# Masks of 64 partitions in place of 128, and their early copies in halves

### Which function is being tuned?

```python
q = split_heads(layernorm(x) @ Wq.T + bq)        # x: 16 x 512 x 256, 16 heads of 16
k, v = split_heads(ctx @ Wk.T + bk), split_heads(ctx @ Wv.T + bv)   # ctx: 16 x 64 x 256
scores = einsum('bhqd,bhkd->bhqk', q * scale, k)
scores = scores + ((1.0 - mask) * -10000.0)[:, None]                # mask: 16 x 512 x 64
x = x + tanh(g_xattn) * (softmax(scores) @ v, heads joined)
x = x + tanh(g_ffn) * ffn(layernorm(x))          # ffn: relu(x Wi + lora of the top expert) Wo
```

### What does the change do?

The mask tiles bt, bm and bh have 64 partitions instead of 128, and the host no longer sends the mask twice, so each transfer moves half the bytes. ACT's one bh operation (128x512, both early units) and its bT operation (64x512, both early units, upper half) become four of 64x256: for each early unit one into bh and one into the upper half of bT. The matmuls for the maxima take their upper operand from bT. Each unit's copies stand ahead of that unit's queries in ACT's list. The later masks' copies are as many as before and read the lower 64 partitions. GpSimd's lower half of bT for both early units waits for all four copies.

```diff
--- before.py
+++ after.py
@@ -89,7 +89,7 @@
         gb_c = packed[:, C_GB:C_GB + E]
         wi_raw = sb("wi_raw", [P, KT, F])
         lb_raw = sb("lb_raw", [P, F])
-        bt, bm = sb("bt", [P, U * T]), sb("bm", [P, U * T])
+        bt, bm = sb("bt", [SK, U * T]), sb("bm", [SK, U * T])
 
         wq = sb("wq", [P, 2, KT, D], F32R)
         wi = sb("wi", [P, 2, KT, F], F32R)
@@ -97,7 +97,7 @@
         lbh, loraB = sb("lbh", [P, F], F32R), sb("loraB", [P, F], F32R)
         gc = sb("gc", [P, KT, GW])
         gA = sb("gA", [P, KT, 2, GW], F32R)
-        bT, bh = sb("bT", [P, U * T], F32R), sb("bh", [P, PARTS * T], F32R)
+        bT, bh = sb("bT", [P, U * T], F32R), sb("bh", [SK, PARTS * T], F32R)
 
         kh, kl = sb("kh", [P, KT, NB, SK], F32R), sb("kl", [P, KT, NB, SK], F32R)
         km, kml = sb("km", [P, NB, KT, HT // 2, SK], F32R), sb("kml", [P, NB, KT, 2, SK], F32R)
@@ -145,7 +145,8 @@
 
         const_done, heads_done, lows_done, clear_done, ident_done, both_done, hot_done, warm_done = (
             sem(n) for n in ("const_done", "heads_done", "lows_done", "clear_done", "ident_done", "both_done", "hot_done", "warm_done"))
-        bt_done, bh_done, bT_hi, bT_lo = sem("bt_done"), sem("bh_done"), sem("bT_hi"), sem("bT_lo")
+        bt_done, bT_hi, bT_lo = sem("bt_done"), sem("bT_hi"), sem("bT_lo")
+        bh_done = Events(sem("bh_done"), 2)
         tanh_done, bv_done, wob_done = (sem(n) for n in ("tanh_done", "bv_done", "wob_done"))
         ka_lower, ka_upper = sem("ka_lower"), sem("ka_upper")
         qa_masks = Events(sem("qa_masks"), 2, PARTS)
@@ -363,8 +364,9 @@
             def bias_low(i, part):
                 pool.wait_ge(bt_done, i + 1)
                 if i == 0:
-                    pool.wait_ge(bh_done, 1)
-                    pool.tensor_tensor(bT[0:SK, part], bm[0:SK, part], bh[0:SK, :].bitcast(F32), ALU.subtract).then_inc(bT_lo, 1)
+                    for u in range(PARTS):
+                        bh_done.wait(pool, u)
+                    pool.tensor_tensor(bT[0:SK, part], bm[0:SK, part], bh[:, :].bitcast(F32), ALU.subtract).then_inc(bT_lo, 1)
                 else:
                     for u in range(PARTS, U):
                         qa_masks.wait(pool, u)
@@ -508,20 +510,21 @@
             def bias_high(i, part):
                 act.wait_ge(m_in[i], DMA)
                 act.wait_ge(const_done, 8)
-                act.activation(bT[SK:P, part], bt[SK:P, part], ACT.Identity, bias=masked[SK:P, :], scale=MASKED).then_inc(bT_hi, 1)
-
-            def bias_both(part):
+                act.activation(bT[SK:P, part], bt[:, part], ACT.Identity, bias=masked[0:SK, :], scale=MASKED).then_inc(bT_hi, 1)
+
+            def early_masks(n):
                 act.wait_ge(m_in[0], DMA)
                 act.wait_ge(const_done, 8)
-                act.activation(bh[:, :], bt[:, part], ACT.Identity, bias=masked[:, :], scale=MASKED).then_inc(bh_done, 1)
+                for dst in (bh[:, cols(n)], bT[SK:P, cols(n)]):
+                    act.activation(dst, bt[:, cols(n)], ACT.Identity, bias=masked[0:SK, :], scale=MASKED).then_inc(bh_done.sem, 1)
 
             def late_masks(n):
                 act.wait_ge(m_in[1], DMA)
                 act.wait_ge(const_done, 8)
                 for a in range(2):
                     r = slice((1 - a) * SK, (2 - a) * SK)
-                    act.activation(qa[r, a, n % 2, :, :], bt[r, cols(n)].unsqueeze(1).to_broadcast([SK, KT, T]), ACT.Identity,
-                                   bias=masked[r, :], scale=MASKED).then_inc(qa_masks.sem, 1)
+                    act.activation(qa[r, a, n % 2, :, :], bt[:, cols(n)].unsqueeze(1).to_broadcast([SK, KT, T]), ACT.Identity,
+                                   bias=masked[0:SK, :], scale=MASKED).then_inc(qa_masks.sem, 1)
 
             def late_keys_upper():
                 act.wait_ge(both_done, 1)
@@ -599,10 +602,10 @@
             keys_high(0)
             keys_high(1)
             left_x(0)
-            bias_both(early_cols)
+            early_masks(0)
             split_queries(0, 0, 1)
             left_x(1)
-            bias_high(0, early_cols)
+            early_masks(1)
             queries_weight_high()
             late_masks(2)
             split_queries(1, 0, 1)
@@ -733,7 +736,7 @@
             def scores_for_max(u, *tiles):
                 for t in tiles:
                     if t == 0:
-                        pe.wait_ge(bh_done, by_batch(u) + 1)
+                        bh_done.wait(pe, u)
                         pe.wait_ge(both_done, 1)
                         pe.wait_ge(km_done, by_batch(u) + 1)
                         set_free(pe, ATT_AFTER[u], 2)
@@ -743,7 +746,7 @@
                         ql_done.wait(pe, u)
                     for a in range(2):
                         r = slice(a * SK, (a + 1) * SK)
-                        pe.matmul(smax_ps(u, NT * t + a)[:, :], bh[r, cols(u, t)], both[r, 0, :].unsqueeze(1).to_broadcast([SK, HT, SK]),
+                        pe.matmul(smax_ps(u, NT * t + a)[:, :], (bh, bT)[a][r, cols(u, t)], both[r, 0, :].unsqueeze(1).to_broadcast([SK, HT, SK]),
                                   start=True, stop=False)
                     for g in range(KT):
                         for a in range(2):
@@ -777,7 +780,10 @@
 
             def score_bias(a, *rows):
                 for i in rows:
-                    pe.wait_ge(bT_hi, by_batch(a) + 1)
+                    if a < PARTS:
+                        bh_done.wait(pe, a)
+                    else:
+                        pe.wait_ge(bT_hi, 1)
                     pe.wait_ge(bT_lo, by_batch(a) + 1)
                     if i == LAST[a]:
                         mT_done.wait(pe, a)
@@ -1348,7 +1354,7 @@
     by_core = {
         "x": list(x.reshape(CORES, U, T, D)),
         "kbundle": [np.concatenate([by_partition(ctxT[:, c, :]), wkT, pack], axis=1) for c in range(CORES)],
-        "maskT": [np.concatenate([np.transpose(mask[c], (3, 0, 2, 1)).reshape(SK, U * T)] * 2, axis=0) for c in range(CORES)],
+        "maskT": [np.transpose(mask[c], (3, 0, 2, 1)).reshape(SK, U * T) for c in range(CORES)],
     }
     shared = {
         "wqT": by_partition(np.transpose(L0_xattn_Wq)),
```

### Where does the old version spend its time?

The page is one execution under the profiler, slowest core; times in us unless marked ns, Lnnn a source line. Parts: engine busy times, 40 slices in busy tenths (PEclk is TensorE's granted clock), DMA queues, the critical chain, the costliest instruction groups (busy, mean ns, idle before and its releaser), DMA issues.

```text
span 103.8 us, 2471 instructions; the slowest of 8 cores (102.6 to 103.8 us)
## 1 busy us (share of the span) xinstructions
PE 96.5 (93%) x939; PEld 86.4 (83%) x939; DVE 66.1 (64%) x188; ACT 47.2 (45%) x86; POOL 40.3 (39%) x87
## 2 busy tenths in 40 slices
PE   5988898989798999999999999999999999999990
PEld 4767686664468999989799998979999999999980
DVE  3337998967999999932189985244796925142521
ACT  4013589788989936056423307761201423222200
POOL 6746279391994899940000900000295200000000
PEclk9999999999999999999999999999999999999999
DMA  1999999920000000000001010000011000000022
GB/s 21 256 217 309 336 394 253 208 58 0 6 3 0 0 0 6 0 0 6 0 0 51 0 51 6 0 0 6 0 51 54 0 6 0 0 0 0 6 101 101
DMA packets 3020, 6.50 MB, mean 63 GB/s; under 512 B 336, under 2 KB 1360, under 8 KB 2880
## 3 DMA queue, kind: packets, MB, share of 16 engines
q1 hardware_dynamic: 3008, 6.34, 21.3%
HBM read 5.29 MB, written 1.05 MB: 61 GB/s over the span
## 4 chain that ended last, share of the span: by engine, by line
PE 72%; DVE 12%; DMA 7%; ACT 3%; issue 2%; SPq 1%; DVEq 0%; ACTq 0%
PE ps L903 8%; PE ps L879 8%; PE ps L905 7%; PE ps L904 7%; PE ps L881 7%; PE ps L880 7%; DMA xt<-x 7%; PE ps L888 4%; PE ps L822 3%; PE ps L786 3%; PE ps L796 3%; PE ps L694 2%; DVE nm L1166 2%; PE ps L769 2%; PE ps L853 2%
## 5 line engine op out<-in xcount | busy, mean ns | idle before, releaser
L1236 DVE SCALAR_TENSOR_TENSOR hl<-ps,hh 128x512 fp32r<-128x512 f32 x16 | 10.7, 687 | 14.5 <-ACT hh L595 14.4
L903 PE MATMUL ps<-wo,hh 128*128 128x256 f32 x64 | 19.0, 297 | 0.0
L879 PE MATMUL ps<-x1h,wi 128*128 128x256 f32 x64 | 18.4, 287 | 0.0
L905 PE MATMUL ps<-wo,hl 128*128 128x256 f32 x64 | 18.0, 281 | 0.0
L904 PE MATMUL ps<-wo,hh 128*128 128x256 f32 x64 | 18.0, 281 | 0.0
L881 PE MATMUL ps<-x1h,wi 128*128 128x256 f32 x64 | 17.9, 280 | 0.0
L880 PE MATMUL ps<-x1l,wi 128*128 128x256 f32 x64 | 17.9, 280 | 0.0
L595 ACT ACTIVATE hh<-ps 128x512 fp32r<-128x512 f32 x16 | 9.3, 598 | 14.0 <-PE ps L888 11.9
L903 PEld LDWEIGHTS ps<-wo,hh 128*128 128x128 f32 x64 | 12.1, 189 | 0.7 <-issue 0.4
L904 PEld LDWEIGHTS ps<-wo,hh 128*128 128x128 f32 x64 | 12.1, 189 | 0.0
L879 PEld LDWEIGHTS ps<-x1h,wi 128*128 128x128 f32 x64 | 12.1, 189 | 0.0
(11 more groups left out here) (148 smaller groups left out, 219.0 us busy)
## 6 DMA issues: line engine op xcount, KB each, us to landing
ob_raw<-obundle SPq DMA_DIRECT2D x1, 1152.0 KB, 12.0
xt<-x SPq DMA_DIRECT2D x4, 256.0 KB, 7.9
wi_raw<-wiT SPq DMA_DIRECT2D x2, 512.0 KB, 11.5
y<-x SPq DMA_DIRECT2D x8, 128.0 KB, 1.8
bt<-maskT SPq DMA_DIRECT2D x2, 256.0 KB, 8.1
lb_raw<-lowT SPq DMA_DIRECT2D x1, 448.0 KB, 14.5
kb_raw<-kbundle SPq DMA_DIRECT2D x1, 431.0 KB, 5.6
vb_raw<-vbundle SPq DMA_DIRECT2D x1, 320.0 KB, 6.5
```

What stands on the lines that cost most here:

```text
L879: pe.matmul(out, wi[:, 0, k, c], x1h[:, f % 2, k, :], start=k == 0 and i % 2 == 0, stop=False)
L903: pe.matmul(o, hh[:, i, c], wo[:, i, 0, :], start=i == 0, stop=False)
L905: pe.matmul(o, hl[:, i, c], wo[:, i, 0, :], start=False, stop=i == FT - 1).then_inc(o_tile[t].sem, 1)
L1236: dve.scalar_tensor_tensor(hl[:, 2 * i:2 * i + 2, :], pairs_of(hidden_bank(f, i)), 0.0, hh[:, 2 * i:2 * i + 2, :].bitcast(F32), ALU.max, A ...
```

### How long did it take before?

| | before |
|---|---|
| measured, median of 3 (range) | 105.69 us (105.57 to 106.11) |
| profiled execution, its time | 105.54 us |
| its span on the slowest core | 103.8 us (all cores 102.6 to 103.8) |
| PE busy / DVE / ACT / POOL | 93% / 64% / 45% / 39% |
| granted TensorE clock | 1.000 on seven cores, 0.998 on core 6 |
| ACT idle ahead of bh, for the mask's DMA | 1.4 us |
| PE idle ahead of the queries of unit 0, for wq's DMA | 0.34 us |
| mask transfers | 2, 256.0 KB each |

### What did the forecast say?

From 13.6 us the chain through ScalarE, then VectorE, was taken to bound, TensorE after 31 us. Copies +0.20 us, or a 0.13 us gain if bm gets in; between them +0.1, giving 105.8 us, range 105.3 to 106.5.

### Faster or slower?

About level: a run takes 0.39% more time than it did.

The changed kernel takes 106.38 us in the median of 20 runs (106.05 to 108.57), and the kernel before, run on the same chips, 105.94 us in the median of 20 (105.57 to 108.23; the 105.69 us above is the median of the first three of them). The ratio is 1.0039, with a 95% interval of 1.0025 to 1.0053: slower by about 0.4 us. The profiled execution took 106.44 us; its span is 104.7 us on core 0, and 103.1 to 104.7 us over the cores. The profiled execution of the kernel before, at 105.54 us, was quicker than any of its 20 runs, so the 0.9 us between the two traces overstate the change.

The account below looks back on a forecast made before the run.

Parts of the forecast that it names:

- the 0.1 us of loss forecast: ScalarE-VectorE chain at the second unit: taken between 0.20 us loss and 0.13 us gain, +0.1 us.
- a term put at nothing: Mask transfers: halved, behind x and query weights, which land as before; they bring nothing on the path.
- That step: Loads: halved mask transfers lie behind x and the query weights, so those land as before; nothing gained on the path.
- The mechanism forecast for this: VectorE's bm: GpSimd's work moves by 0.87 us, so bm may get in behind its wq operation, ending near 18.50.
- The gain of 0.13 us that was forecast: VectorE's bm, if it gets in behind GpSimd's wq, ends near 18.50 us instead of 18.63.
- The strongest way to be slower: VectorE's bm can't get in between GpSimd's wq and km, ends at 19.50, 0.87 us late; time 106.6 us.
- taken to fit in idle time: ScalarE, ahead of the first unit's queries: the pair of mask copies fits in idle time.

Follow-up runs that it names:

- the trace whose clock fell on two cores: Kernel before with its old copies, mask transfers narrowed to 64 partitions (128 KB), upper 64 filled with ones by VectorE: 107.2 us, ratio 1.0061.
- its second trace: The changed kernel itself run once more, unaltered, for a second trace: 106.31 us, ratio 1.0043 to the kernel before.

### Why was the prediction right in its number and missed the cause?

- **The number.** 105.8 us with a range of 105.3 to 106.5 was forecast, and 0.66 on a change within 0.5%. Measured were 106.38 us and a ratio of 1.0039 (1.0025 to 1.0053), inside both, but the 0.1 us of loss forecast is about a quarter of the 0.4 us measured. That it came out inside is luck: the 0.1 us was to come from ScalarE's copies, which cost nothing, and the loss that did come was from a term put at nothing.

- **The main cause, which the prediction had ruled out.** It said that the masks' transfers lie behind x and the query weights, so that these land as before, and that the transfers bring nothing on the path. That step failed. The 0.4 us come from the two mask transfers to 64 partitions, which slow the loads around them, those issued ahead of them too: with the new copies and the wide transfers of before the kernel was at 0.9996 of the time before; with the old copies and narrow transfers at 1.0061; with the same 128 KB sent to 128 partitions at 0.9994; with no mask transfer at 0.9968. With narrow transfers the queries' first matmul, which waits for its weights, started at 10.59 to 11.11 us on the mean of the cores, and with wide ones or none at 9.91 to 10.35. Between 9 and 11 us the core's DMA engines, busy throughout in either case, moved 236 to 246 GB/s on the mean of the cores with narrow transfers and 312 to 354 with wide ones or none.

- **Half the partitions, half the ports.** The Trainium skill, page "SBUF — State Buffer", section "Door 1: The DMA port swizzle (why `[64,N]` ≈ `[32,N]`)", has it that partitions 0 to 63 reach 8 of the 16 ports by which DMA writes SBUF, and 0 to 127 all 16. By it, as an estimate from the number of ports alone, half the bytes through half the ports gain no time. The traces agree, and show a loss: on the mean of the eight cores 256 KB on 128 partitions landed 7.7 and 7.9 us after issue, 128 KB on 64 partitions 8.2 to 8.7 us (four traces), and 128 KB on 128 partitions 7.7 us; on the slowest cores of the kernels before and after it was 8.1 and 9.3 us.

- **How the late loads reach the end.** ScalarE's second xf copy (of the second unit's transposed x) is the point behind which either kernel takes the same time. Averaged over four traces of each kind, the statistics of x's second unit start at 9.48 us with wide transfers or none and 9.86 with narrow ones, and the second xf copy at 13.06 and 13.63; without the trace whose clock fell on two cores the latter two are 9.81 and 13.48. So 0.33 of 0.42 us come from x's landing. By itself this landing moves as much from trace to trace, but the tail of that load, from the eighth to the last of its sixteen completions, is 1.23 to 1.39 us with wide transfers or none and 1.56 to 1.90 with narrow ones. The rest is from weights and masks, which overtake x as the last to arrive on some cores: the xf copy follows the statistics of x by 3.56 us where x is last, and on core 0 of the changed kernel by 3.97, there 1.80 us behind the late mask.

- **The copies on ScalarE.** Forecast: 2 x 0.46 us in place of 0.72, so 0.20 us more. The pair took 1.06 us instead of 0.75, 0.31 more, as a 64x256 copy of the mask is 0.51 us and not 0.46, a figure taken from a copy out of PSUM. As the pair also started 0.15 us sooner behind the xf copy, the queries behind it came only 0.17 us later, and VectorE gave these back: its mask operation bm, 0.79 us instead of 0.95 on the slowest core, ended 5.42 us after the xf copy, as against 5.41 before. The mechanism forecast for this is what the trace shows: GpSimd's delayed work lets bm in behind GpSimd's wq operation, and bm ends 0.29 us after it. The gain of 0.13 us that was forecast did not come, as the copies, and GpSimd's work behind them, ended 0.13 us later than reckoned. From the xf copy to the third unit's xh copy it is 16.8 us on six cores of the kernel before and on all eight of the changed one. On core 5 of the kernel before GpSimd was late enough to let bm in as well, and bm ended 4.91 us after the xf copy; so the new copies are free against the common case, not against that one.

- **The strongest way to be slower** that was named, bm waiting for GpSimd's km as well, with 106.6 us, did not happen: bm got in between two GpSimd operations that follow each other directly.

- **Where the pair of copies does cost.** Ahead of the first unit's queries it was taken to fit in idle time. It doesn't for these queries: their first copy came 1.07 us behind the start of bh on core 0, and 0.63 us behind it on the slowest core of the kernel before. But it is 1.06 to 1.08 us on seven cores with the wide transfers too, and there the kernel loses nothing.

What stays open is how the narrow transfer slows those issued ahead of it. That its writes compete for ports with the lagging part of x and the weights fits all runs, but no run shows a port. Each narrow transfer here also has 64 rows where the wide ones have 128, and goes to the lower half; no run sent 128 rows to 64 partitions, so the number of rows is not told apart from the partitions they reach.

### What carries over to other kernels?

A transfer's bytes are not its price: before a load is cut from 128 partitions to 64, look at what it shares the queue with, and at the landings of the loads ahead of it, not only of its own. To halve a load without this loss, keep the 128 partitions and shorten the rows, which cost nothing here (0.9994 of the time before). When several cores and loads decide the start, compare the distance between two landings over all cores, since a landing by itself moves by half a microsecond between traces of kernels that take the same time.

### What did the runs show of the hardware that was not expected?

- 128 KB to 64 partitions landed later than 256 KB to 128 partitions at the same place in the queue (9.3 us against 8.1 on the slowest cores, 8.2 to 8.7 against 7.7 and 7.9 on the mean of the cores), and the query weights ahead of them came 0.3 to 0.5 us later behind x (distance 0.98 to 1.14 us against 0.65 to 0.71). A core's DMA engines can be counted as busy throughout and yet move 236 to 246 GB/s instead of 312 to 354.
- A wait of TensorE for these weights of 1.86 us was followed by a fall of its granted clock to 0.54, after which eight matmuls took 3.57 us instead of 1.99; waits of 1.34 us on core 0 of the changed kernel and of 1.72 us on core 5 in its second trace were not followed by one (1.99 us each).
- VectorE's bm, which takes 0.41 us with GpSimd idle, took 0.95 and 0.79 us beside it on the slowest cores of the kernels before and after and ended 0.28 to 0.29 us after the GpSimd operation that was running, even with the next one directly behind.
